# Adjacency blocks of a graph attention layer loaded in four transfers of 256 output rows each

## What was changed

Each block is loaded by four transfers of 256 of the 1024 output rows, one behind the other on the same queue. All four count up the block's semaphore, and those who wait for the block wait for 64 in place of 16. Each of a transfer's reads is a quarter as long, and GpSimd issues 32 transfers in place of 8. Nothing else is changed.

```diff
--- before.py
+++ after.py
@@ -39,6 +39,7 @@
 FEATURE_ORDER = list(range(8, 16)) + list(range(8))
 OPERAND_ORDER = (0, 2, 1, 3)
 MASK_SLOTS = 4
+PARTS = 4
 
 UNIT_STEPS = 28
 OUT_STEPS = 4
@@ -268,7 +269,7 @@
             sp.wait_ge(sB_full, 4)
             sp.wait_ge(x_summed, Q)
             for half in range(HALVES):
-                sp.wait_ge(adj_in[2 * half + 5], 16)
+                sp.wait_ge(adj_in[2 * half + 5], 16 * PARTS)
                 sp.dma_start(xr[:, half * HT:(half + 1) * HT, :], rows_of(x)[:, half * HT:(half + 1) * HT, :]
                              ).then_inc(xr_in[half], 16)
             for n in range(H, UNITS):
@@ -297,7 +298,10 @@
             pool.wait_ge(made, 1)
 
             def load_edges(m):
-                pool.dma_start(Mt[:, m // Q, m % Q], adj_cols[m]).then_inc(adj_in[m], 16)
+                size = HALF // PARTS
+                for i in range(PARTS):
+                    cols = slice(i * size, (i + 1) * size)
+                    pool.dma_start(Mt[:, m // Q, m % Q, cols], adj_cols[m][:, cols]).then_inc(adj_in[m], 16)
 
             def operands(h, j, t0, nt):
 
@@ -576,7 +580,7 @@
                 m, k = ORDER[n][0] * Q + q, 4 * n + q
                 slot = k % MASK_SLOTS
                 for i in range(w):
-                    dve.wait_ge(adj_in[m + i], 16)
+                    dve.wait_ge(adj_in[m + i], 16 * PARTS)
                 wait(dve, used, 2 * (k + w - 1 - MASK_SLOTS) + 2)
                 dve.wait_ge(u_done, k + w)
                 u = words(Us, q, w)
```

## The computation

```python
h = einsum('bnd,hde->bhne', x, W)
weight = where(adj == 1, leaky_relu(e_src[:, :, :, None] + e_dst[:, :, None, :], 0.01), -1e9)
att = softmax(weight, axis=-1)
out = relu(einsum('bhij,bhje->bhie', att, h) + bias) + h
out = layernorm(out, 1e-6) * gamma + beta      # over each head's 64
y = layernorm(x + heads_side_by_side(out), 1e-5)
```

## Where the time went without the edit

| what | before |
|---|---|
| median of 3 runs | 250.93 us (248.97 to 252.53) |
| the profiled execution's own time | 250.34 us |
| its span, slowest core (all cores) | 248.5 us (242.8 to 248.5) |
| busy: PE, DVE, ACT, POOL | 188.6, 187.2, 185.4, 152.1 us |
| chain that ended last | DVE 39%, PE 24%, issue 11%, DMA 9%, POOL 8%, ACT 5% |
| adjacency queue | 1152 packets, 4.19 MB written, 21.2% of 16 engines' span |
| instruction queue | 35 packets, 0.57 MB, 1.0% |
| adjacency transfer, issue to landing | 14.0 us median, 10.5 to 29.3 |
| GpSimd idle until VectorE's `rs` | 31.8 us in 5 waits after 90 us |

### One profiled run, no edit

The page is one execution under the profiler, slowest core; times in us unless marked ns, Lnnn a source line. Parts: engine busy times, 40 slices in busy tenths (PEclk is TensorE's granted clock), DMA queues, the critical chain, the costliest instruction groups (busy, mean ns, idle before and its releaser), DMA issues.

```text
span 248.5 us, 9576 instructions; the slowest of 8 cores (242.8 to 248.5 us)
## 1 busy us (share of the span) xinstructions
PE 188.6 (76%) x4370; PEld 179.2 (72%) x4370; DVE 187.2 (75%) x383; ACT 185.4 (75%) x174; POOL 152.1 (61%) x110
## 2 busy tenths in 40 slices
PE   8999597669596927894999799969929995977000
PEld 8688465669586927893999699969929995976000
DVE  1124868965669840999199999999999999948880
ACT  2569998995598999099959799999979994051400
POOL 1030038989999999999991890592089959960000
PEclk9988979958997988998699979979986997999655
DMA  5969997607483897583100000000000000005022
GB/s 119 316 86 74 88 89 71 164 3 50 41 60 31 158 107 78 164 181 124 50 3 7 3 3 3 5 0 5 3 3 3 3 7 0 5 3 171 0 84 94
DMA packets 7965, 15.27 MB, mean 61 GB/s; under 512 B 624, under 2 KB 5488, under 8 KB 7920
## 3 DMA queue, kind: packets, MB, share of 16 engines
q0 software_dynamic: 1152, 4.19, 21.2%
q1 hardware_dynamic: 6624, 10.16, 14.9%
q10 hardware_dynamic: 144, 0.26, 0.3%
HBM read 25.04 MB, written 2.16 MB: 109 GB/s over the span
## 4 chain that ended last, share of the span: by engine, by line
DVE 39%; PE 24%; issue 11%; DMA 9%; POOL 8%; ACT 5%; SPq 1%; POOLq 0%; DVEq 0%
DVE Lm L584 9%; DVE Gm L583 9%; PE acc L523 6%; PE acc L520 6%; PE acc L519 5%; PE acc L521 5%; DMA Mt<-adj_cols 5%; ACT Us L380 4%; DMA xT<-x_cols 4%; DVE seen L589 3%; DVE st L642 2%; POOL Xh L310 2%; POOL Tt L308 2%; DVE st L628 2%; POOL Xh L309 2%
## 5 line engine op out<-in xcount | busy, mean ns | idle before, releaser
L380 ACT ACTIVATE Us<-sB,dpos 128x1024 fp8e4<-128x1024 f32 x128 | 168.7, 1440 | 22.6 <-DVE Lm L584 19.3
L519 PE MATMUL acc<-Xh,Gm 128*128 128x65 f16 x1024 | 148.8, 201 | 26.0 <-DVE Lm L584 12.9
L523 PE MATMUL acc<-Xh,Lm 128*128 128x65 f16 x1024 | 148.5, 202 | 5.1 <-issue 5.1
L520 PE MATMUL acc<-Xh,Gm 128*128 128x65 f16 x1024 | 148.7, 203 | 4.3 <-issue 4.3
L521 PE MATMUL acc<-Xh,Lm 128*128 128x65 f16 x1024 | 148.5, 201 | 0.0
L519 PEld LDWEIGHTS acc<-Xh,Gm 128*128 128x128 fp8e4 x1024 | 106.0, 103 | 25.9 <-DVE Lm L584 13.5
L520 PEld LDWEIGHTS acc<-Xh,Gm 128*128 128x128 fp8e4 x1024 | 105.0, 102 | 7.7 <-issue 7.7
L523 PEld LDWEIGHTS acc<-Xh,Lm 128*128 128x128 fp8e4 x1024 | 105.6, 103 | 3.8 <-issue 3.8
L521 PEld LDWEIGHTS acc<-Xh,Lm 128*128 128x128 fp8e4 x1024 | 106.1, 104 | 0.1
L583 DVE TENSOR_TENSOR Gm<-Us,Mt 128x2048 uint32<-128x2048 uint32 (+1 forms) x18 | 44.2, 2456 | 26.4 <-PE acc L526 18.9
L584 DVE SCALAR_TENSOR_TENSOR Lm<-Us,Mt 128x2048 uint32<-128x2048 uint32 (+1 forms) x18 | 49.5, 2752 | 0.0
(11 more groups left out here) (110 smaller groups left out, 169.4 us busy)
## 6 DMA issues: line engine op xcount, KB each, us to landing
Mt<-adj_cols POOLq DMA_DIRECT2D x8, 512.0 KB, 14.0
sB<-score_rows SPq DMA_DIRECT2D x6, 512.0 KB, 9.7
xT<-x_cols SPq DMA_DIRECT2D x4, 512.0 KB, 8.3
xT<-x SPq DMA_DIRECT2D x2, 1024.0 KB, 14.2
out<-xT SPq DMA_DIRECT2D x1, 1024.0 KB, 5.8
out<-xT SPq DMA_DIRECT2D x1, 512.0 KB, 3.0
out<-xT SPq DMA_DIRECT2D x2, 256.0 KB, 2.2
wc<-w_cols ACTq DMA_DIRECT2D x1, 256.0 KB, 3.4
```

The source lines that it names most:

```text
L380: last = nc.scalar.activation(Us[:, q, :, c], sB[:, h, :], ACT.Relu, bias=dpos[:, h, 4 * q + c:4 * q + c + 1], scale=BIG, saturate=False)
L519: nc.tensor.matmul(to[:, 0:E1], upper, v[:, 0:E1], start=first, stop=False, skip_group_check=True)
L520: nc.tensor.matmul(to[:, 0:E1], upper, v[:, E1:2 * E1], start=False, stop=False, skip_group_check=True)
L523: last = nc.tensor.matmul(to[:, E1:2 * E1], lower, v[:, 3 * E1:4 * E1], start=False, stop=(q == Q - 1 and c == 3), skip_group_check=True)
```

## A guess before measuring

TensorE was taken to lose 11.9 us waiting for code behind long adjacency reads. 8 us of gain, less 1 us for the first mask and part taken back by VectorE, gave 6.5 us net: 244.5 us, range 239 to 252.

## On the chip

Run time went up by 2.9%.

The changed kernel takes 257.11 us (median of 4 runs, 256.29 to 257.53) against 251.06 us before (4 runs, 248.97 to 252.53). The ratio is 1.0288, with a 95% interval of 1.0226 to 1.035: it is slower by 2.9%, where 244.5 us had been forecast. Each median takes in all runs, while each ratio is formed from the runs in the faster of the chip's two states alone, so that it can differ from the quotient of the two medians beside it.

The account below looks back on a forecast made before the run.

Parts of the forecast that it names:

- the extra issues: GpSimd's added transfer issues: block 0's last quarter about 1.8 us later, later blocks 4 x 3 x 0.61 = 7.3 us.
- shorter reads let TensorE's code through sooner: TensorE's four holes, 11.9 us: quarter-size transfers leave code fetches a quarter to wait behind; 10.6 us can be had.
- the term of 8 us of gain: TensorE's holes during the later adjacency transfers: three quarters of the 10.6 us that can be had go.
- What VectorE would take back of the gain: VectorE becomes the limit sooner and takes part of the gain back; no separate size given, 6.5 us net remain.
- Block 0 a microsecond later: First mask, which waited for block 0 until 25.18 us: last quarter issued about 1.8 us later, 1 us counted as loss.
- GpSimd's operands for the later heads early enough: GpSimd's later-block issues cost it 7.3 us, but third-head operands were 9 us early or more and it idles later.
- The way to no gain: Holes come from the adjacency stream's engine share and stay; smaller packets and issues delay block 0 and operands 3 us: 254 us.

## Afterwards

### Why the prediction was wrong

**The main cause, which the prediction did not have.** The change is slower first of all because GpSimd runs out of room for descriptors, the entries that tell the DMA engines what to move. It can have seven of the short transfers outstanding; the eighth, twelfth and sixteenth are issued only 0.35 us after the fourth, eighth and twelfth have landed, on every core, and GpSimd does nothing else meanwhile. Its first product of TensorE's operands slips from 34.2 to 41.0 us (mean of the cores; 34.6 to 43.9 us on the slowest one), and VectorE reads the first finished head at 79.2 us in place of 75.2 us, which is 4 of the 5.7 us that the last one is late. With only the first four blocks split the kernel took 257.16 us (ratio to the kernel before 1.0215); the same kernel with four times the room took 250.3 us (ratio 1.001). With all blocks split the room takes the ratio from 1.0288 to 1.0106. By these figures it is worth about 2 of the 2.9 points. The large room also took 0.7% off the kernel before, without a trace that shows where; if that gain counts for the other kernels too, the wait for room is worth 1.1 to 1.3 points. Block 3 of the adjacency landed at 51.5 us in place of 43.3 us, but that is no part of this cause: with the first four blocks split and the large room it landed at 51.5 us as well, and the kernel lost nothing. The prediction priced the extra issues at 0.61 us each, and before the change GpSimd had been idle until 34.8 us, which would have hidden all twelve of them at the front. The duration was nearly right (0.56 us was measured); the limit on how many may be outstanding was missing. The Trainium skill, "DMA: Bandwidth & Descriptors", section "SWDGE vs HWDGE vs iDMA", says that GpSimd writes such descriptors into rings in the on-chip memory; the traces agree in so far as the room kept for them decides the wait.

**The step that failed: shorter reads let TensorE's code through sooner.** The prediction took four holes in TensorE's work (11.9 us on the chain) for code that waits behind long adjacency reads, and expected three quarters of 10.6 us back. That these holes are missing code, TensorE out of instructions, is borne out: in all the traces 580 of 606 stand at places 256 matmuls and weight loads apart, and in one of 9.43 us a single packet of code started 7 us after the hole began and took 0.91 us. But shorter reads made the holes longer: 14.4 us before and 16.2 us after (sums from 55 to 135 us, mean of the cores), 17.5 us with only the last four blocks split, 18.1 us with all split and enough room. Wherever the last four blocks stayed whole the sum was 13.6 to 14.7 us. So shortening the reads doesn't shorten the wait of the code, and the term of 8 us of gain was a loss instead. (What VectorE would take back of the gain can't be seen, as there was none.) The prediction leant on a rule of the Trainium skill, "DMA: Bandwidth & Descriptors", section "Queues, rings and completion order", that an engine changes queues between packets; it may hold, but the gain that I drew from it is not in any run. The section "Instruction fetch mechanics" of "Runtime: NRT & Kernel Launch" in the Trainium skill calls the crossing of a 16 KiB block of code mostly hidden; in the trace before the crossings show no hole after 135 us, and beside busy DMA queues they cost the 14.4 us above.

**The second cost.** Splitting the last four blocks alone took 257.02 us (ratio 1.0225), with the front in time and the first head read at 75.3 us. It shows up as those longer holes. The same bytes keep the DMA engines busier: on the slowest core the adjacency queue took 21.2% of 16 engines' 248.5 us for 1152 packets, which is 0.73 us for one in the mean, and 24.8% of 255.7 us for 4608 with all blocks split, which is 0.22 us for one or 0.88 us for four, a fifth more for the same data. Over the eight cores it is less, a tenth more (835 us of engine time before, 923 us after). Cut by partitions instead, with long reads and as many transfers, the last four cost 251.09 beside 250.69 us; with short reads in half as many transfers they cost 260.04 us. In that last kernel TensorE's holes were 18.5 us even on the four cores where GpSimd waited under 2 us for room. By this the short reads carry the larger part, though it isn't shown by how much: the intervals of the two kernels with four transfers, 1.0108 to 1.0341 with short reads and 1.0026 to 1.0181 with long ones, overlap. What stays open: how much of it is the number of transfers, how much of the 260.04 us is GpSimd waiting for room again (up to 12.5 us on one core), how a short read holds up code, and why the costs do not add (1.0215 and 1.0225 alone, 1.0288 together). The later issue of the residual and score loads explains none of it: held back by 8 us with whole blocks the kernel took 249.69 beside 249.83 us, and with them released early, all blocks split and the large room it took 253.32 beside 249.83 us (ratio 1.0137), no better than the same kernel with the loads released late, which took 255.12 beside 251.85 us (ratio 1.0106).

**Block 0 a microsecond later.** The prediction counted 1 us of loss for the first mask, which waits for this block. It was not there: the first mask starts at 24.8 us in place of 25.2 us, although its last quarter is issued later.

**GpSimd's operands for the later heads early enough.** The prediction let the issues for the later blocks cost nothing, since these operands had been 9 us early or more. This held where the first issues did not wait: in the kernel with only the last four split, TensorE waited for GpSimd between 55 and 135 us for 0.3 us on one core and not at all on the others. In the changed kernel it did, for 3.6 us on the slowest core, since GpSimd started late.

**The way to no gain**, 254 us, had the holes staying and GpSimd's work late, and was right in direction. It priced both at 3 us together; the front alone cost 4 us at the first head, and the holes grew instead of staying. The range ended at 252 us, so the result was outside it.

### What to carry to other kernels

Before a transfer issued by GpSimd is cut into pieces, count how many pieces would be outstanding at once: beyond what its descriptor room holds, the issue blocks the engine and everything that it computes. Here 7 of 16 fitted, and four times the room freed all sixteen. If a split is wanted, cut so that each read stays long; with the last four blocks cut by partitions the adjacency queue took 21.6% of the DMA engines, with the same blocks cut along the rows 23.0%. A hole of TensorE that nothing in the profile releases can be told for missing code by its place: count the matmuls and weight loads between such holes. Holes in TensorE beside busy DMA queues are not cured by smaller pieces: here those made them longer.

### What the runs showed of the hardware that was not expected

- GpSimd issues 0.56 us apart until seven transfers of 128 reads are outstanding, then blocks for 8.7 us and goes on in groups of four, each 0.35 us after the fourth, eighth or twelfth transfer has landed. With four times the room, sixteen go out in 8.68 us. With 256 reads per transfer it blocked at the second transfer of a block already, for up to 9.2 us.
- With reads of 4 KB of int32 that are turned into 1 KB of fp8, a packet of the adjacency queue took 0.22 us of a DMA engine in the mean on the slowest core, with reads of 16 KB 0.73 us: four short ones cost 0.88 us. Over the eight cores the queue's engine time rose from 835 to 923 us.
- TensorE's holes stand 256 matmuls and weight loads apart, at the same places on every core and in every kernel, and only while the DMA queues are busy: none stands after 135 us.
- TensorE's program without loops stood still for 9.43 us at one place, while a single 0.02 MB packet of code moved and the queue of the ordinary loads held 83.5% of the DMA engines.
